# A fused vision-tower layer on one core: seven zero products behind LN1's variance, weight products behind the first convolution, batch 1's input rows held for the convolution's weights, and TensorE's lane count read later

## The chip, the cores and the metric

The kernel runs on one core of one Trainium2 chip. The metric is the device time of one launch in microseconds (us). The kernel before took 100.24 us (median of three runs, 99.98 to 102.52). One execution was also recorded by the hardware profiler: it took 99.58 us, of which the span from the first to the last recorded instruction is 97.7 us. All times inside the kernel come from that execution. What changes is mostly the order of instructions on TensorE (PE), one wait on the queue of SyncE (SP), and the order of copies on VectorE (DVE). ScalarE (ACT) and GpSimd (POOL) keep their programs.

## The reference

Input x has 2 batches of 64 channels x 128 time steps x 64 series. Three stages follow each other.

```
# token stage: patches of 16 steps, stride 8, real FFT, one linear map
h = rfft(patches(x)) @ W.T                      # 2 batches x 1024 tokens x 64
# attention stage (a selective scan), on LN1(h)
x_int, res = split(LN1(h) @ W_in)               # 128 + 128 wide
xc   = silu(conv4(x_int) + conv_b)              # causal, depthwise, 4 taps
dl, Bm, Cm = split(xc @ W_x, [16, 80])
delta = softplus(dl @ W_dt + b_dt)
e    = exp(sum of later delta * A);  s = cumsum(delta*u*B*e) / (e + 1e-12)
h = h + ((sum_n s*C + u*D) * silu(res)) @ W_out
# feed-forward stage, on LN2(h): 64 groups of 32 tokens, each with one of 16 experts
f = relu(LN2(h) @ Wi.T + bi)
for l in 0, 1: f = relu(f @ Ws[l].T + bs[l] + f @ Wr[l, route].T + br[l, route] + f)
out = h + f @ Wo.T + bo
```

## The kernel before, in words

Each engine has its own program, written out by hand as a list of steps. The steps of different engines are tied together by semaphores alone, so on each engine the written order is the order of execution. The two batches are called 0 and 1, and each batch's 1024 tokens are cut into two halves of 512 columns.

The transfers. SP issues, in this order, the DFT constants and half of the token weights, batch 0's input rows (`load_x`, L267, eight transfers of 256 KB of which ACT issues two), the constants of LN1 (L284), the first half of batch 1's rows (`load_x(1, 0)`, four transfers), the shared expert weights (L286), the weights `wi` and `won` of the feed-forward stage (L288, L289), two blocks of 512 KB of expert weights with four route numbers read into registers after each (`routes`, L279), a third block, the second half of batch 1's rows (`load_x(1, 1)`), batch 1's last time step (L300), and the fourth block of expert weights. POOL issues, once 12 route numbers are in its registers and batch 0's first rows have landed, the convolution's inputs `w_in2` and `taps` (both on semaphore `s_convw`, L330, L331), then `cb`, the identity matrix and other constants (`s_const`, L333, L334), and smaller weights. Later SP and POOL each copy 32 of the 64 groups' expert weights, 128 KB each, from `wexp` to `wsel` (L305, L380), once all eight blocks of four experts have been transposed (`s_exa` at 8).

The work of batch 0 on PE: `tokens` (L658, token products of the rows), `centered` (L698) and `variance` (L705) for LN1, then `attn_weights` (L674, a transpose that needs the identity matrix, `s_const`), three products of a tile of zeros (`keep_warm`, L924), `conv` (L717, four taps on two halves, from `w_conv`, which DVE makes at L1044 out of `w_in2` and `taps`, and from the normalised tokens `xn`, L1097), `residual` (L728, the gate branch), `delta_weights` (L683, `wdt` times the transposed part of `wx`), `ffn_weights` (L678, L679, transposes of `wi` and `won`, which need `s_wio`), and `delta` (L736), which needs `wdelta`, DVE's copy of the result of L683 (L1074). Then `first_in` (L742), two blocks of `experts` (L918, transposes of expert weights that POOL has added the shared weights to at L358), `tokens(1, 0)`, two more blocks, `tokens(1, 1)`, which waits for `s_x11a` and `s_x11b`, and batch 1's LN1.

The lane count. `ends_in_out(0)` (L756 to L759) counts in how many channels the scan's fast form is safe. DVE casts the count to a number (`counted`, L1162). PE, ACT and DVE each read it into a register (`lanes_of`, L764 on PE) and run the general form of the scan only if it is under 256 (`general`, L768). In the profiled execution no instruction of the general form appears.

The functions that the change touches, and what calls them, follow.

Of the kernel before, what the change touches and what calls it, by code (L numbers as in the profile page):

```python
# [25 lines left out]
HL = L // 2  # L26
# [9 lines left out]
def tower(nc, x, tok_w, w_in, conv_k, conv_b, w_x, w_dt, b_dt, a_log, d_par, w_out,  # L36
# [5 lines left out]
    with ctx:  # L42
# [151 lines left out]
        ld = {n: sem(n) for n in names_load}  # L194
# [66 lines left out]
        def _(sp):  # L261
# [5 lines left out]
            def load_x(b, k):  # L267

                for g in range(2):
                    for h in range(2):  # L270
                        load_pairs(sp, b, k, h, g)
# [10 lines left out]
                load_pairs(sp, 0, 0, 0, g)  # L282
            load_x(0, 1)
            sp.dma_start(cst[:, C_CC:C_DFT], const[:, C_CC:C_DFT]).then_inc(ld["s_ln1c"], 16)  # L284
            load_x(1, 0)
            sp.dma_start(wsh[:, :, :], ws.rearrange("l s h d -> h (l s) d")).then_inc(ld["s_ws"], 16)  # L286
            for k in range(2):
# [344 lines left out]
        def _(pe):  # L632
# [38 lines left out]
            def attn_weights():  # L671
                pe.wait_ge(ld["s_const"], 32)
                pe.wait_ge(ld["s_attw"], 48)
                nc.tensor.transpose(ps[1][1][0:RK, 0:DI], wx[:, 0:RK], ident).then_inc(s_wtr, 1)  # L674

            def ffn_weights():
                pe.wait_ge(ld["s_wio"], 48)
                nc.tensor.transpose(ps[1][1][:, 512:512 + HID], wi2[:, :, :], ident)  # L678
                nc.tensor.transpose(ps[1][1][:, 640:640 + DM], won[:, :], cst[0:DM, C_ID:C_ID + DM]).then_inc(s_ftr, 1)  # L679

            def delta_weights():
                pe.wait_ge(s_wtrc, 1)
                mm(ps[1][1][:, 384:384 + DI], wxT[:, :], wdt[:, :], start=True, stop=True).then_inc(s_wd, 1)  # L683
# [18 lines left out]
            def variance(part, nth):  # L702
                b = nth // 3
                pe.wait_ge(s_sq, nth)
                mm(part(ps[b][0]), c_bd, part(slot(b, K0)), start=True, stop=True).then_inc(s_var, 1)  # L705

            def conv(b):

                pe.wait_ge(s_wconv, 1)
                pe.wait_ge(s_xn, b + 2)  # L710
                if b == 1:
                    pe.wait_ge(s_exa, 5)
                for k in reversed(range(KC)):
                    if k == KC - 2:
                        pe.wait_ge(s_halo, b + 1)
                    for c in range(2):
                        last = mm(half(ps[b][1], c), w_conv[64 * c:64 * c + 64, k, :],  # L717
                                  xn[b][64 * c:64 * c + 64, k:k + HL], start=k == KC - 1, stop=k == 0)
                last.then_inc(s_xc, 1)

            def residual(b):

                pe.wait_ge(s_xn, b + 2)
                if b == 1:
                    pe.wait_ge(s_exa, 7)
                for c in range(2):
                    rows = slice(64 * c, 64 * c + 64)
                    last = mm(half(ps[b][0], c), w_in2[rows, DI:2 * DI], xn[b][rows, KC - 1:KC - 1 + HL],  # L728
                              start=True, stop=True)
                last.then_inc(s_res, 1)  # L730

            def delta(b, c):

                pe.wait_ge(s_prep, 1)
                pe.wait_ge(s_u, back(b, c))
                mm(half(ps[b][1], c), wdelta[:, :], half(u[b], c), start=True, stop=True).then_inc(s_dz, 1)  # L736
# [25 lines left out]
            def lanes_of(b):  # L762
                pe.wait_ge(s_flag, b + 1)
                return pe.value_load(count[0:1, b:b + 1], min_val=0, max_val=256)  # L764

            def general(b, lanes):

                with pe.If(lanes < 256):  # L768
                    pe.wait_ge(s_m, 2 * b + 2)
                    with pe.Fori(1, NS) as n:  # L770
                        pe.wait_ge(g_cp[b], n * 3)
                        pe.wait_ge(g_y[b], n)
                        halves(ps[b][1], bc(wcur[:, 0:1], [DI, 128]), u[b]).then_inc(g_B[b], 1)
                        pe.wait_ge(g_w[b], n)
                        halves(ps[b][1], bc(wcur[:, 1:2], [DI, 128]), u[b]).then_inc(g_C[b], 1)
# [145 lines left out]
            def keep_warm(n, bank):  # L921

                for _ in range(n):
                    mm(bank, warm[:, 0:128], warm[:, :], start=True, stop=True)  # L924
# [10 lines left out]
            centered(0, 1)  # L935
            variance(first, 1)
            variance(second, 2)
            attn_weights()
            keep_warm(3, ps[1][0][:, 0:HL])
            conv(0)  # L940
            residual(0)
            delta_weights()
            ffn_weights()
            delta(0, 1)
            delta(0, 0)
            first_in(0)
# [6 lines left out]
            tokens_last(1)  # L953
            ends_in_out(0)
            centered(1)
            lanes = lanes_of(0)
            experts(4)
            variance(whole, 3)
            experts(5)
            first_out(0)  # L960
            experts(6)
            experts(7)
            general(0, lanes)
            conv(1)
            residual(1)
            delta(1, 1)
            delta(1, 0)
            first_in(1)
# [46 lines left out]
        def _(dve):  # L1015
# [274 lines left out]
            halo(0)  # L1290
            attn_weights()
            out_weights()
            delta_weights()
            ffn_weights()
            routes()
            first_in(0, 0)
            first_in(0, 1)
# [114 lines left out]
```

## Time and profile before

| | before |
|---|---|
| median of three runs | 100.24 us (99.98 to 102.52) |
| profiled execution | 99.58 us, its span 97.7 us |
| mean granted TensorE clock | 0.973 of full |
| busy: PE / DVE / ACT / POOL | 88% / 56% / 57% / 42% of the span |
| moved by DMA | 16.87 MB, 173 GB/s over the span |

"Busy" is the time in which an engine executes something that is recorded; a wait is not busy. The chain of waits is followed back from the last instruction: at each step to the thing that released it, or to the instruction before it on its engine. Time to landing of a transfer runs from the start of its issue to its last semaphore update. "issue" is time in which an engine waited for nothing that the profile shows. A line number names the line of the kernel that issued the instruction, and a line can be that of a helper.

### The profile page before, as it was taken

How to read it: one execution, taken by the hardware profiler on the slowest of the kernel's cores; microseconds unless marked ns; L12 is line 12 of the kernel's file. 1: busy time of each engine (PE TensorE's matmuls, PEld its weight loads, DVE VectorE, ACT ScalarE, POOL GpSimd, SP SyncE). 2: the span in 40 equal slices, each digit the busy share in tenths (PEclk: the TensorE clock that was granted, in tenths of full speed). 3: DMA queues.
4: the chain of work that ended last, by engine and by line, in shares of the span. 5: the costliest groups of instructions: out<-in, count | busy, mean ns of one | idle time of the engine just before them, and what ended most of it. 6: DMA issues, size and time to landing. Idle time of an engine off the chain costs nothing.

```text
span 97.7 us, 1958 instructions
## 1 busy us (share of the span) xinstructions
PE 86.4 (88%) x601; PEld 46.0 (47%) x601; DVE 55.2 (56%) x116; ACT 55.5 (57%) x95; POOL 40.8 (42%) x67
## 2 busy tenths in 40 slices
PE   5999996783999999998799999679889999999980
PEld 1376542341444464544554343216378525379670
DVE  2005220307301999999938866999998823245260
ACT  0133021263707999897799499958895427533400
POOL 3000099998059782083000899998940000000000
PEclk9999999999589999999999999999999999999996
DMA  1899999999999999200000699999998756302304
GB/s 32 188 215 207 201 197 186 207 251 185 225 306 209 174 187 179 69 0 0 3 0 0 216 318 315 315 317 319 319 311 278 240 185 211 107 7 47 67 3 107
DMA packets 24265, 16.87 MB, mean 173 GB/s; under 512 B 5963, under 2 KB 23054, under 8 KB 24254
## 3 DMA queue, kind: packets, MB, share of 16 engines
q1 hardware_dynamic: 19894, 11.02, 53.2%
q0 software_dynamic: 2080, 4.88, 16.7%
q10 hardware_dynamic: 2280, 0.84, 4.9%
q8 instruction: 5, 0.08, 0.3%
q14 instruction: 6, 0.05, 0.2%
HBM read 7.82 MB, written 0.52 MB: 85 GB/s over the span
## 4 chain that ended last, share of the span: by engine, by line
PE 54%; ACT 14%; DMA 13%; POOLq 6%; issue 5%; POOL 3%; DVE 1%; ACTq 1%
PE ps L717 9%; DMA cst<-shape_constants 9%; PE ps L658 7%; PE ps L860 6%; POOLq L322 6%; PE ps L918 4%; DMA rid<-in_L_ffn_route_id 4%; PE ps L748 4%; PE ps L825 2%; PE ps L831 2%; PE ps L879 2%; PE ps L736 2%; PE ps L742 2%; PE ps L869 2%; ACT xs L475 1%
## 5 line engine op out<-in xcount | busy, mean ns | idle before, releaser
L380 POOL DMA_DIRECT2D wsel<-wexp x32 | 17.2, 537 | 10.1 <-issue 9.7
L658 PE MATMUL ps<-xs,weff 128*128 128x512 f32 x32 | 14.5, 596 | 0.9 <-DMA xs<-in_x 0.9
L358 POOL TENSOR_TENSOR wrn<-wrn,wsh 128x512 f32<-128x512 f32 x8 | 10.7, 1336 | 6.7 <-DMA wrn<-in_L_ffn_Wr 6.3
L658 PEld LDWEIGHTS ps<-xs,weff 128*128 128x128 f32 x32 | 5.8, 190 | 7.6 <-issue 5.7
L924 PE MATMUL ps<-warm 128*128 128x512 bf16 x24 | 8.3, 510 | 1.2 <-DVE warm L1026 1.2
L717 PE MATMUL ps<-xn,w_conv 64*128 64x512 f32 x32 | 8.7, 689 | 0.0
L860 PE MATMUL ps<-wsel,xs 128*32 128x128 f32 x256 | 8.0, 274 | 0.4 <-ACT xs L542 0.3
L860 PEld LDWEIGHTS ps<-wsel,xs 128*32 128x32 f32 x256 | 6.7, 110 | 1.9 <-ACT xs L542 1.3
L546 ACT ACTIVATE xs<-ps 128x512 f32<-128x512 f32 x8 | 4.7, 594 | 4.8 <-PE ps L860 4.8
L1254 DVE COPY xs<-ps 128x512 f32<-128x512 f32 x6 | 4.1, 690 | 5.2 <-PE ps L869 5.1
L440 ACT ACTIVATE tok<-ps 64x512 f32<-64x512 f32 x3 | 3.1, 1032 | 5.3 <-PE ps L658 5.2
L717 PEld LDWEIGHTS ps<-xn,w_conv 64*128 64x128 f32 x32 | 3.4, 220 | 4.6 <-issue 4.6
L869 PE MATMUL ps<-cst,xs 128*128 128x128 f32 x32 | 5.1, 282 | 0.5 <-ACT xs L546 0.4
L918 PEld LDWEIGHTS ps<-cst,wrn 128*128 128x128 f32 x32 | 3.7, 141 | 3.8 <-issue 3.8
L320 POOL DMA_DIRECT2D w_in<-in_L_attn_W_in x2 | 1.1, 536 | 10.4 <-issue 10.4
L465 ACT ACTIVATE u<-ps,cb 128x512 f32<-128x512 f32 x4 | 2.5, 683 | 4.5 <-PE ps L717 4.5
L918 PE MATMUL ps<-cst,wrn 128*128 128x128 f32 x32 | 4.3, 273 | 0.8 <-issue 0.8
L924 PEld LDWEIGHTS ps<-warm 128*128 128x128 bf16 x24 | 2.8, 122 | 4.7 <-issue 2.5
L1156 DVE TENSOR_TENSOR_SCAN xs<-onecol,xs 128x512 f32<-128x512 f32 x4 | 4.9, 1237 | 0.0
L869 PEld LDWEIGHTS ps<-cst,xs 128*128 128x128 f32 x32 | 3.4, 141 | 2.8 <-issue 1.6
L1038 DVE COPY weff<-ps 64x256 f32<-64x256 f32 x2 | 0.9, 428 | 6.9 <-PE ps L647 6.8
L427 ACT ACTIVATE wexp<-ps 128x512 f32<-128x512 f32 x8 | 4.5, 585 | 0.3 <-PE ps L918 0.3
(158 smaller groups left out, 171.0 us busy)
## 6 DMA issues: line engine op xcount, KB each, us to landing
wsel<-wexp SPq DMA_DIRECT2D x32, 128.0 KB, 3.2
wsel<-wexp POOLq DMA_DIRECT2D x32, 128.0 KB, 4.0
xs<-in_x SPq DMA_DIRECT2D x14, 256.0 KB, 8.9
wrn<-in_L_ffn_Wr SPq DMA_DIRECT2D x4, 512.0 KB, 8.4
xs<-in_x ACTq DMA_DIRECT2D x2, 256.0 KB, 5.8
out_tokens<-xs SPq DMA_DIRECT2D x4, 128.0 KB, 2.0
taps<-in_L_attn_conv_k POOLq DMA_DIRECT2D x1, 256.0 KB, 9.0
cst<-shape_constants POOLq DMA_DIRECT2D x1, 160.0 KB, 8.5
```

The lines of the kernel that those rows point to most:

```text
L322: return {g: pool.value_load(rid[0:1, g:g + 1], min_val=0, max_val=NE - 1) for g in groups}
L358: pool.tensor_tensor(wrn[:, l, e:e + 4, :], wrn[:, l, e:e + 4, :], bc(wsh[:, l:l + 1, :], [HID, 4, HID]), ALU.add).then_inc(s_pre, 1)
L380: pool.dma_start(wsel[:, g:g + 1, :, :], wexp[:, bass.ds(picked[g], 1), :, :]).then_inc(s_selp[g // 32][g // 16 % 2], 16)
L427: act.activation(wexp[:, e:e + 4, l, :], experts_to(k).rearrange("p (e h) -> p e h", h=HID), ACT.Copy).then_inc(s_exa, 1)
L546: act.activation(half(slot(b, K1), c), layer_of(b, c), ACT.Relu).then_inc(s_r1 if l == 0 else s_r2, 1)
L658: last = mm(half(ps[b][0], k), weff[:, q, :, :], xs[:, b, 8 * k:8 * k + 8, V * q:V * q + V], start=q == 0, stop=q == 3)
L717: last = mm(half(ps[b][1], c), w_conv[64 * c:64 * c + 64, k, :], xn[b][64 * c:64 * c + 64, k:k + HL], start=k == KC - 1, stop=k == 0)
L860: last = mm(to[GT * k:GT * k + GT, 128 * i:128 * i + 128], h[:, t:t + GT], wsel[:, g0 + per * i + k, l, :], start=False, stop=True, skip_g ...
L869: last = nc.tensor.transpose(ps[b][1][:, cols], slot(b, K1)[:, cols], ident)
L918: last = nc.tensor.transpose(experts_to(k)[:, 128 * i:128 * i + 128], wrn[:, l, e + i, :], ident)
L924: mm(bank, warm[:, 0:128], warm[:, :], start=True, stop=True)
L1156: v.tensor_tensor_scan(half(w, c), bc(onecol[:, 0:1], [128, HL]), half(w, c), 0.0 if c == 0 else w[:, HL - 1:HL], ALU.mult, ALU.add).then_ ...
```

## The change

Four things change.

1. SP waits, after LN1's constants and before batch 1's first rows, until both halves of `w_in2` and the `taps` have landed (`s_convw` at 48).
2. On PE, `keep_warm` stands right behind the second `variance` and has seven products instead of three. `conv(0)` follows it. `attn_weights` comes behind `conv(0)`, and `ffn_weights` comes ahead of `delta_weights`.
3. On PE, `lanes_of(0)` and `general(0, lanes)` move from the two sides of batch 1's LN1 and of four expert blocks to a place behind `residual(1)`.
4. On DVE, `ffn_weights` comes ahead of `delta_weights`, as on PE.

```diff
@@ -282,6 +282,7 @@
                 load_pairs(sp, 0, 0, 0, g)
             load_x(0, 1)
             sp.dma_start(cst[:, C_CC:C_DFT], const[:, C_CC:C_DFT]).then_inc(ld["s_ln1c"], 16)
+            sp.wait_ge(ld["s_convw"], 48)
             load_x(1, 0)
@@ -935,12 +936,12 @@
             variance(first, 1)
             variance(second, 2)
+            keep_warm(7, ps[1][0][:, 0:HL])
+            conv(0)
             attn_weights()
-            keep_warm(3, ps[1][0][:, 0:HL])
-            conv(0)
             residual(0)
+            ffn_weights()
             delta_weights()
-            ffn_weights()
             delta(0, 1)
@@ -953,16 +954,16 @@
             ends_in_out(0)
             centered(1)
-            lanes = lanes_of(0)
             experts(4)
             variance(whole, 3)
             experts(5)
             first_out(0)
             experts(6)
             experts(7)
-            general(0, lanes)
             conv(1)
             residual(1)
+            lanes = lanes_of(0)
+            general(0, lanes)
             delta(1, 1)
@@ -1290,8 +1291,8 @@
             attn_weights()
             out_weights()
+            ffn_weights()
             delta_weights()
-            ffn_weights()
             routes()
```

PE's instructions from LN1 of batch 0 to the first delta product, before (rows 6 to 15 of its list):

```order
L698 MATMUL ps<-tok,cst 64x256 x4
L705 MATMUL ps<-xs,cst 128x256 x2
L674 MATMUL ps<-cst,wx 16x128
L924 MATMUL ps<-warm 128x512 x3
L717 MATMUL ps<-xn,w_conv 128x512 x8
L728 MATMUL ps<-xn,w_in 128x512 x2
L683 MATMUL ps<-wdt,wxT 128x128
L678 MATMUL ps<-cst,wi 128x128
L679 MATMUL ps<-cst,won 128x64
L736 MATMUL ps<-u,wdelta 128x512 x2
```

and the same stretch in the changed kernel, whose line numbers are one higher:

```order
L699 MATMUL ps<-tok,cst 64x256 x4
L706 MATMUL ps<-xs,cst 128x256 x2
L925 MATMUL ps<-warm 128x512 x7
L718 MATMUL ps<-xn,w_conv 128x512 x8
L675 MATMUL ps<-cst,wx 16x128
L729 MATMUL ps<-xn,w_in 128x512 x2
L679 MATMUL ps<-cst,wi 128x128
L680 MATMUL ps<-cst,won 128x64
L684 MATMUL ps<-wdt,wxT 128x128
L737 MATMUL ps<-u,wdelta 128x512 x2
```

The transpose of `wx` has moved from ahead of the zero products to behind the convolution, and the transposes of `wi` and `won` now stand between the residual and the product that `wdelta` is made of.

PE's instructions of batch 1's LN1 up to its first delta product in the changed kernel:

```order
L699 MATMUL ps<-tok,cst 64x512 x2
L919 MATMUL ps<-cst,wrn 128x128 x4
L706 MATMUL ps<-xs,cst 128x512
L919 MATMUL ps<-cst,wrn 128x128 x4
L749 MATMUL ps<-u,wx 128x512 x2
L919 MATMUL ps<-cst,wrn 128x128 x8
L718 MATMUL ps<-xn,w_conv 128x512 x8
L729 MATMUL ps<-xn,w_in 128x512 x2
L765 TENSOR_LOAD count
L765 ISA x2
L769 COMPARE_AND_BRANCH
```

Before, the load of the count (L764 there) stood between the first and the second of these rows, and the compare and branch ahead of L717.

## Rows read from the trace of the kernel before

**Rows 1.** The profile's page: PE's clock and DMA's busy share in 40 slices.
```profile
PEclk9999999999589999999999999999999999999996
DMA  1899999999999999200000699999998756302304
```

**Rows 2.** The chain of waits: start in us, us, what.
```profile
23.64 0.28 PE ps L674
23.92 0.97 PE ps L924 x3
24.90 4.95 PE ps L717 x16
29.85 0.86 PE ps L728 x4
...
31.59 1.92 PE ps L736 x4
...
40.40 3.44 PE ps L658 x8
...
46.23 0.79 issue
...
51.54 3.66 PE ps L717 x16
```

**Rows 3.** Two stretches: length, busy of PE, PEld, DVE, ACT, POOL, clock, DMA, GB/s.
```profile
21.60:23.60 2.00, 0.01 (x1) 0.00 (x0) 1.08 (x3) 1.28 (x4) 1.86 (x3) 1.00 1.14 225
...
24.80:27.50 2.70, 2.70 (x7) 1.19 (x8) 0.63 (x3) 1.79 (x3) 0.72 (x1) 0.50 1.19 253
```

**Rows 4.** Timeline, 22 to 24 us: start, us, engine, line, what, idle before.
```profile
22.49 0.69 DVE L1044 TENSOR_TENSOR w_conv<-w_in,taps 128x512 f32<-128x512 f32 x1 [3.05 <-DMA taps<-in_L_attn_conv_k]
22.53 0.42 ACT L458 ACTIVATE xs<-xs 128x256 f32<-128x256 f32 x1
...
23.21 0.76 DVE L1097 TENSOR_TENSOR xn<-ps,xs 128x256 f32<-128x256 f32 x2
```

**Rows 5.** Timeline, where transfers are issued.
```profile
8.62 1.39 SPq L284 DMA_DIRECT2D cst<-shape_constants  x1
...
13.42 0.57 POOL L320 DMA_DIRECT2D taps<-in_L_attn_conv_k  x1
...
18.13 0.50 SPq L289 DMA_DIRECT2D won<-in_L_ffn_Wo  x1
18.67 7.64 SPq L275 DMA_DIRECT2D wrn<-in_L_ffn_Wr  x3
```

**Rows 6.** Line L255: ns min/median/max, first and last start us.
```profile
L255 SPq DMA_DIRECT2D xs<-in_x x14: 595/1212/2278, 2.0 to 30.2; - x14
```

**Rows 7.** DMA issues near 9, 13.5, 18.3 and 30.3 us: KB each, us to landing.
```profile
cst<-shape_constants SPq DMA_DIRECT2D x1, 96.0 KB, 9.0
...
taps<-in_L_attn_conv_k POOLq DMA_DIRECT2D x1, 256.0 KB, 9.0
...
won<-in_L_ffn_Wo SPq DMA_DIRECT2D x1, 32.0 KB, 9.1
...
xs<-in_x SPq DMA_DIRECT2D x1, 256.0 KB, 9.8
```

**Rows 8.** Timeline, DVE's copies of two transposed weights.
```profile
31.63 0.29 DVE L1054 COPY wiT<-ps 128x128 f32<-128x128 f32 x1 [0.18 <-PE ps L679]
31.83 0.21 DVE L1055 COPY woT<-ps 128x64 f32<-128x64 f32 x1
```

**Rows 9.** Line L764: ns min/median/max, first and last start us.
```profile
L764 PEldq TENSOR_LOAD <-count x2: 488/726/963, 45.9 to 68.8; - x2
```

**Rows 10.** SP's last wsel issues, and PE's product that needs the last group.
```profile
80.69 2.44 SPq L305 DMA_DIRECT2D wsel<-wexp  x4
...
wsel<-wexp SPq DMA_DIRECT2D x2, 128.0 KB, 2.0
...
86.56 1.08 PE L860 MATMUL ps<-wsel,xs 128*32 128x128 f32 x32
```

## The prediction, made before the changed kernel had run

> **What bounds the kernel now.** I read the page first, then the chain of waits, then the stretches in which the chain has something other than back-to-back PE work, and last the transfers that such a stretch waits for. On the page PE's clock has one dip inside the kernel, in the 11th and 12th slice, and the DMA engines are full from the third slice to the sixteenth, up to about 39 us [rows 1]. From 23.64 to 50 and beyond the chain is PE's own work, one piece behind the other. So the question is where PE starts late, runs slowly, or is held by its own program.
>
> The chain gives three such places. First, the transpose of `wx` starts at 23.64 and the convolution only behind it and three zero products, at 24.90 [rows 2], although the convolution needs neither. Second, in the 2.00 us from 21.60 PE is busy for 0.01 us. After that the granted clock is down: 0.50 of full (1.2 GHz) from 24.80 to 27.50 [rows 3], and back at full (2.4 GHz) in the 13th slice [rows 1]. The same 16 convolution records take 4.95 us in batch 0 and 3.66 us in batch 1 [rows 2]. Third, at 46.23 PE has 0.79 us of "issue" [rows 2]: PE's first load of the lane count starts at 45.9 and takes 0.49 to 0.96 us [rows 9], and the expert block behind it has to wait for it.
>
> **The change part by part.**
>
> *Conv(0) starts earlier.* It now needs `xn` and `w_conv` alone. ACT's last exponential of LN1 ends at 22.95, and DVE normalises in two steps of 0.38 us, which before had to follow `w_conv`, 22.49 to 23.18 [rows 4]. If the taps land before about 22 us, `w_conv` is out of the way, the first half is normalised while ACT works on the second, and `xn` is ready at 22.95 + 0.4 = 23.4. Conv(0) then starts at 23.4 instead of 24.90: 1.5 us. If the taps land as before, it is 24.0 (0.9 us).
>
> *It runs at the full clock.* Seven zero products at 0.21 to 0.32 us (three took 0.97 across the falling clock, so 0.32 each [rows 2]; at the full clock an estimate from this is 0.21, if most of the 0.97 was at the lower level, and I take 0.21) fill 21.6 to 23.1. What is left idle is 0.3 us, not 2.0. I take the full clock: 3.66 us for 4.95, gain 1.29, conv(0) ends at 27.06. These zero products themselves lie beside the norm and cost nothing while they end before 23.4; at 0.32 us each they would end at 23.85 and cost 0.4.
>
> *Steps behind it.* Transpose of `wx` 0.28 and residual 0.86 [rows 2] end at 28.2, against 30.71: 2.5 us gained. Now comes the first new wait. The transposes of `wi` and `won` need the transfer that was issued at 18.13 and landed 9.1 us later, at 27.2 [rows 5, 7]. Before, PE came to it at 31.1. With the hold it lands L later, where L is the delay of everything on SP's queue. At L = 1.2 it is there at 28.4; 0.46 us for both transposes and 0.41 us for the delta weights bring PE to 29.3. DVE now copies `wiT` and `woT` (0.29 + 0.21) ahead of `wdelta` [rows 8], which is as large as `wiT`, so `wdelta` is ready at about 29.75 and delta starts at 29.8 instead of 31.59 [rows 2]: **1.8 us** gained at this point. DVE's own later steps move with `wdelta`, by somewhat more.
>
> *The hold, L.* The taps' issue starts at 13.42 and they land 9.0 us later, at 22.4 [rows 5, 7]. Transfers of 32 to 256 KB of SP and POOL alike take 9 to 10 us [rows 7], where 128 KB late in the kernel take 2.0 [rows 10]. So I read these 9 us as waiting behind what was issued earlier, batch 1's rows among it. SP's last transfer ahead of them is the 96 KB of constants, issued at 8.62, landed at 17.6 [rows 5, 7]. Behind it come 128 KB of `w_in2` and 256 KB of taps; at some 200 GB/s (225 and 253 in the two stretches [rows 3], less for the small packets here) that is 1.9 us, so the hold ends near 19.5 and not at 22.4. POOL's other transfers (280 KB) cover another 1.4 us, in which SP's first rows start. Bytes are not lost but for holes: I estimate 0.3 us there. SP then no longer has 9 us of backlog, and its reads of route numbers show: from 18.67 three expert blocks took 7.64 us of queue time, of which some 2 us each stand behind two of them [rows 5]; they may leave up to 1 us of hole each. This gives L = 0.3 to 2.3, and I take 1.2, near the middle, as no row shows a hole of this kind. On the low side L could even be a little negative, as fewer transfers interleave.
>
> A rule of the Trainium skill speaks against this reading. The rows show similar waits on both queues [rows 7]. "DMA: Bandwidth & Descriptors", section "Queues, rings and completion order", says that each DMA engine goes round-robin between the queues that have work, a packet at a time. By it the taps would not wait for SP's backlog but share with it. That would leave the hold longer and L larger, which is the slower rival below.
>
> *The second new wait.* PE's `tokens(1, 1)` starts at 40.40 and needs the last 256 KB of batch 1's rows at its half, 42.1 [rows 2]. That transfer is issued at 30.2 and takes 9.8 us, so it landed at 40.0 [rows 6, 7]: slack 2.1. With PE 1.8 earlier and the rows L later, the gain behind this point is the smaller of 1.8 and 2.1 - L: with L = 1.2 it is **0.9 us**. So L decides how much of the first gain survives.
>
> *The count read later.* PE goes from `centered(1)` straight to an expert block. The variance product then waits for ACT's square instead, and by the steps that follow conv(1) starts 0.7 to 0.8 us earlier; I take **0.75**. At its new place the count has been ready for some 9 us. The second count's load starts at 68.8 [rows 9], while PE is in the middle of products, and does not show in the chain as a gap of its own, so I cost the new place at nothing: the cover is conv(1) and the residual, 4.5 us of issued products. Without cover it costs the 0.79 us again, ahead of delta(1, 1).
>
> *What ends later things.* The `wsel` copies start when the eighth expert block is transposed. The last four are issued from 80.69 to 83.1 and land 2.0 us after issue, 85 or so, and are needed at 86.56 [rows 10]. The expert blocks move forward by 0.9 + 0.36 = 1.3 us, the products by 1.65, so 1.5 us of slack shrinks to about 1.1: no wait.
>
> **Sum.** 0.9 + 0.75 = 1.65 us. The profiled execution took 99.58, so its like would take 97.9. The median of the runs shown, 100.24, lies 0.66 above it, so I forecast **98.6 us**.
>
> **The rivals.**
>
> *A. The forecast* (L of 0.6 to 2.0): 0.1 to 1.5 us of the first gain and 0.75 behind it, 98.0 to 99.4. Chance 0.43.
>
> *B. Batch 1's last rows are not late* (L up to 0.3). Then 1.8 + 0.75 = 2.55 us are gained: 97.7. For it: the DMA engines are full up to 39 us [rows 1], so there is work to fill a hole with. Against it: SP's register reads. Chance 0.25.
>
> *C. Slower: the hold starves the DMA engines.* If the taps do not wait for SP's backlog but for their own queue, the hold ends at about 21.5. POOL's transfers need 3.3 us behind 17.6, so from 20.9 nothing is left, and batch 1's rows, issued at 21.5, come 2 us later (the 2.0 us of [rows 10]): 2.6 us of hole, with 1.0 for the register reads L = 3.6. `tokens(1, 1)` then ends 1.5 us later than before, the late count gives 0.75 back, and the time is 101.0. It decides from L = 2.85 on. Chance 0.14.
>
> *D. The clock falls in spite of the zero products*, since the work from 18.7 to 21.6 is thin too. Conv(0) takes 4.95, ends at 28.35, and delta starts 0.5 us earlier than before. Batch 1's rows then are in time, and 0.5 + 0.75 gives 99.0. Chance 0.08.
>
> *E. The count costs the same behind residual(1)*: 0.75 is paid back on the way to delta and to DVE's products: 99.3. Chance 0.07. What is left, 0.03, is something I don't see.
>
> **How the numbers follow.** The predicted time is that of A, 98.6. The range 97.2 to 100.8 takes in A, B, D, E and the lower part of C. A change of 2%, about what a measurement of this kernel can tell from none, is 98.24 and 102.24. Under 98.24 lie nearly all of B (0.23) and about a third of A (0.15): faster 0.38. Over 102.24 lies only a C with L near 5: 0.03. The rest, 0.59, is within 2%.
>
> **What the changed profile would show.** The clock row without its dip, or with (D). The chain: conv(0) at 23.4 for 3.7 us, if `w_conv` is made by 22 us. The taps' landing: near 19.5, against 21.5 or more in C. A wait of PE for `wi` or `won` of no more than 0.5 us. In `tokens(1, 1)` a wait of PE for `in_x` of about 0.9 us: none means B, over 2.5 us means C. No "issue" ahead of the fifth expert block, and none behind residual(1). The prediction is wrong as a whole if L is over 2.85, or if PE waits in a place that I did not name, as for POOL's expert sums, which need expert blocks that are late too.

## The result and the profile after

The changed kernel takes **101.23 us** (median of 4 runs, 100.13 to 102.41), the kernel before, on the same chip, 100.11 (4 runs, 99.69 to 102.52). The ratio is 1.0152, with an interval of 1.0079 to 1.0225. The forecast was 98.6 with a range of 97.2 to 100.8, so it was wrong in its sign, and the time lies outside its range. The profiled execution of after took 102.41 us, with a span of 100.5. The ratios here and below leave out executions more than 1.5% above the fastest of the same kernel (the profiled ones of after and of e9 are among them), so they can differ from the ratio of two medians, and a fall of the clock that makes an execution that long does not count in them.

The page of after, clock and DMA's share in 40 slices, then GB/s; it answers to [rows 1]:

```profile
PEclk9999999999999999998599999999999999999999
DMA  1999999549999999400000599999997566401304
GB/s 31 190 190 203 201 192 206 118 80 224 201 273 248 249 198 211 110 3 0 3 0 0 166 315 309 316 316 316 315 316 243 171 209 208 160 3 28 83 3 104
```

The clock's dip in the 11th and 12th slice is gone, but there is one in the 19th and 20th. In the 8th and 9th slice DMA has a hole: 118 and 80 GB/s where its neighbours have 200.

The chain of waits of after (start us, us, what), against [rows 2]:

```profile
13.84 5.55 DMA taps<-in_L_attn_conv_k
19.40 0.59 SPq L255
...
24.40 6.00 DMA won<-in_L_ffn_Wo
30.45 0.33 PE ps L679
...
31.78 1.98 PE ps L737 x4
...
45.30 1.14 DVE tok L1083 x2
...
53.77 3.66 PE ps L718 x16
```

The chain now runs through the hold: the taps, then SP's issues, then `won`, for which PE waits. Delta starts at 31.78, where it started at 31.59. Before, the chain was PE alone from 23.64 to past 50. Now DVE stands in it at 45.30, and conv(1) starts 2.2 us later than before.

Two stretches of after (length, busy of PE, PEld, DVE, ACT, POOL, clock, DMA, GB/s):

```profile
17.60:22.50 4.90, 4.17 (x19) 2.33 (x20) 1.66 (x4) 1.80 (x5) 4.67 (x9) 1.00 0.52 95
...
47.00:50.50 3.50, 3.50 (x10) 1.45 (x7) 3.23 (x9) 1.93 (x4) 0.00 (x0) 0.53 0.01 2
```

and the first of them in the trace of before:

```profile
17.60:22.50 4.90, 3.28 (x17) 1.67 (x15) 0.92 (x4) 2.71 (x7) 4.60 (x10) 1.00 1.12 230
```

While SP is held and until its rows flow, DMA moves 95 GB/s instead of 230. Over 4.9 us that is 0.66 MB less, or 2.9 us at 230 GB/s. Two more traces of the same kernel, taken in the experiments, have 101 and 102 GB/s there. Finer stretches of after show when bytes flow again:

```profile
19.00:19.50 0.50, 0.50 (x4) 0.23 (x2) 0.02 (x1) 0.02 (x1) 0.50 (x2) 1.00 0.28 58
...
21.00:21.50 0.50, 0.40 (x5) 0.07 (x1) 0.17 (x1) 0.50 (x2) 0.50 (x1) 1.00 0.01 4
...
22.00:22.50 0.50, 0.50 (x4) 0.35 (x3) 0.00 (x0) 0.34 (x1) 0.42 (x2) 1.00 0.76 200
```

The rate has fallen before the hold ends at 19.40, and SP's first transfer behind it moves nothing to speak of until 21.5, 2.1 us after the start of its issue. Its landing was at 24.3, 4.9 us after it. Further on, PE had nothing to do for 1.24 us at 45.3, and the granted clock is then 0.53 (1.2 GHz) from 47.0 to 50.5.

SP's queue and PE in the trace of after:

```profile
19.40 3.29 SPq L255 DMA_DIRECT2D xs<-in_x  x4
...
24.40 0.50 SPq L290 DMA_DIRECT2D won<-in_L_ffn_Wo  x1
...
24.50 3.71 PE L718 MATMUL ps<-xn,w_conv 64*128 64x512 f32 x16 [0.43 <-DVE xn L1098]
...
30.45 0.33 PE L679 MATMUL ps<-cst,wi 128*128 128x128 f32 x1 [0.98 <-DMA won<-in_L_ffn_Wo]
```

Against [rows 5], `won` is issued 6.3 us later, and since it takes 6.0 us and not 9.1 [rows 7] it lands at 30.4, 3.2 us later. Now POOL and DVE, which the chain of before did not name. First after:

```profile
32.20 10.85 POOL L359 TENSOR_TENSOR wrn<-wrn,wsh 128x512 f32<-128x512 f32 x6 [2.84 <-DMA wrn<-in_L_ffn_Wr]
...
40.44 1.47 DVE L1142 SCALAR_TENSOR_TENSOR xs<-xs,bdt 128x512 f32<-128x512 f32 x1
41.95 1.64 DVE L1149 TENSOR_TENSOR xs<-xs 128x512 f32<-128x512 f32 x1
43.52 1.75 DVE L1142 SCALAR_TENSOR_TENSOR xs<-xs,bdt 128x512 f32<-128x512 f32 x1
```

then before:

```profile
28.43 5.30 POOL L358 TENSOR_TENSOR wrn<-wrn,wsh 128x512 f32<-128x512 f32 x4 [1.03 <-DMA wrn<-in_L_ffn_Wr]
...
40.50 0.74 DVE L1141 SCALAR_TENSOR_TENSOR xs<-xs,bdt 128x512 f32<-128x512 f32 x1
41.27 0.69 DVE L1148 TENSOR_TENSOR xs<-xs 128x512 f32<-128x512 f32 x1
41.88 1.76 DVE L1141 SCALAR_TENSOR_TENSOR xs<-xs,bdt 128x512 f32<-128x512 f32 x1
```

POOL's eight sums of expert blocks start 3.8 us later, and so run beside DVE's steps: the same three DVE instructions take 4.86 us instead of 3.19. The third is long in both, as in both POOL adds beside it. POOL's sums slow down as well, from 1336 ns to 1670 on average.

**A table of three stretches.** Since an execution's first 25 us vary by up to 2 us, I compare traces by the first record of conv(0), of conv(1), and the end of the span:

| kernel | conv(0) at | to conv(1) | to the end |
|---|---|---|---|
| before | 24.83 | 26.63 | 46.3 |
| before, another execution (e9) | 24.70 | 27.37 | 46.3 |
| after | 24.50 | 29.20 | 46.8 |
| after, second trace (e11) | 24.11 | 26.38 | 47.7 |
| after, third trace (e16) | 24.43 | 27.70 | 46.7 |
| after without POOL's last reads (e13) | 23.98 | 27.35 | 46.3 |
| after without the hold (e15) | 24.34 | 25.72 | 46.3 |
| after without the hold, first trace (e1) | 23.82 | 25.72 | 47.1 |

The three traces of after have 0.7 to 3.5 us more than those without the hold in the second stretch, and up to 1.4 us more in the third, where the trace of e1 is long as well. So in these traces more of the loss lies ahead of conv(1) than behind it, and how much in each varies.

### The profile page after: what moved, and what is told of

It is laid out like the page before. It is cut to its first block, busy times and chain, and to the rows that moved or that the text cites. A ratio compares the mean times of both kernels' runs of the same rounds, so it can differ in the third digit from the quotient of the medians.

```text
span 100.5 us, 1966 instructions
## 1 busy us (share of the span) xinstructions
PE 87.7 (87%) x605; PEld 46.0 (46%) x605; DVE 56.9 (57%) x116; ACT 55.5 (55%) x95; POOL 43.4 (43%) x67
## 4 chain that ended last, share of the span: by engine, by line
PE 38%; DMA 16%; ACT 15%; issue 9%; DVE 8%; POOLq 6%; SPq 5%; POOL 1%; ACTq 1%; DVEq 0%
DMA won<-in_L_ffn_Wo 6%; PE ps L861 6%; POOLq L323 6%; DMA taps<-in_L_attn_conv_k 6%; DMA rid<-in_L_ffn_route_id 4%; PE ps L718 4%; PE ps L749 3%; SPq L255 3%; PE ps L919 2%; DVE xs L1142 2%; PE ps L826 2%; PE ps L832 2%; PE ps L880 2%; PE ps L737 2%; PE ps L743 2%
## 5 line engine op out<-in xcount | busy, mean ns | idle before, releaser
L359 POOL TENSOR_TENSOR wrn<-wrn,wsh 128x512 f32<-128x512 f32 x8 | 13.4, 1670 | 3.7 <-DMA wrn<-in_L_ffn_Wr 3.2
L925 PE MATMUL ps<-warm 128*128 128x512 bf16 x28 | 8.9, 478 | 1.2 <-DVE warm L1027 1.2
L718 PE MATMUL ps<-xn,w_conv 64*128 64x512 f32 x32 | 7.4, 600 | 0.4 <-DVE xn L1098 0.4
L919 PE MATMUL ps<-cst,wrn 128*128 128x128 f32 x32 | 4.9, 295 | 0.0
L1142 DVE SCALAR_TENSOR_TENSOR xs<-xs,bdt 128x512 f32<-128x512 f32 x4 | 4.7, 1178 | 0.0
```

Source lines behind the costliest of these rows:

```text
L359: pool.tensor_tensor(wrn[:, l, e:e + 4, :], wrn[:, l, e:e + 4, :], bc(wsh[:, l:l + 1, :], [HID, 4, HID]), ALU.add).then_inc(s_pre, 1)
L919: last = nc.tensor.transpose(experts_to(k)[:, 128 * i:128 * i + 128], wrn[:, l, e + i, :], ident)
L1142: v.scalar_tensor_tensor(q, half(slot(b, K0), c), bdt[:, 0:1], q, ALU.add, ALU.mult).then_inc(s_w, 1)
```

## The experiments

Each of the five groups of experiments had its own executions of the kernel before beside it, with medians of 100.12, 99.93, 99.81, 99.85 and 100.06 us, and each ratio is to those. A group has one heading below. Only e15 stands under two: its times belong to the group of e13 to e16.

### Which part costs: e1 to e4

e1 is after without the wait; e2 is before with the wait alone:

```diff
             sp.dma_start(cst[:, C_CC:C_DFT], const[:, C_CC:C_DFT]).then_inc(ld["s_ln1c"], 16)
-            sp.wait_ge(ld["s_convw"], 48)
             load_x(1, 0)
```

> The changed kernel without SP's wait for the convolution's weights; everything else of the change stays. Theory H (the hold costs all of it, because everything on SP's queue lands later): the sum of the other parts is left. The taps land near 22.4 us, conv(0) starts near 24.0 and ends near 27.7 at the full clock, delta starts near 30.2 instead of 31.59, and the count gives 0.75: ratio 0.975 to 0.985 against the kernel before. Rival P (the order on PE or the later count is what costs): 1.00 to 1.015, with a gap that is not a transfer.

> The kernel before with nothing but SP's wait for the convolution's weights. Theory H: the taps land near 19.5, but the identity matrix and all else of PE's order stay, so PE gains up to 1 us ahead of the convolution; the expert weights land 2 to 4 us later. If the loss comes from POOL's sums of expert weights that then run beside DVE's scan (theory C), DVE's L1141 and L1148 at 38 to 45 us take 1.5 to 1.8 us each instead of 0.7, and the ratio is 1.01 to 1.04, more than for the whole change. If only late transfers cost (rival T), L1141 and L1148 stay at 0.7 us and the ratio is 0.99 to 1.01.

e3 is before with the count read later, e4 before with the products and weights moved on PE and DVE:

```diff
-            lanes = lanes_of(0)
...
-            general(0, lanes)
             conv(1)
             residual(1)
+            lanes = lanes_of(0)
+            general(0, lanes)
```

> The kernel before with the read of the lane count and the general form moved behind residual(1), nothing else. If the read was a cost of 0.79 us at its old place and is covered at the new one: ratio 0.990 to 0.995, and no issue gap ahead of L918 at 46 us. Rival: it costs the same ahead of delta(1, 1), or the variance product's wait for ACT takes its place: 0.997 to 1.003.

> The kernel before with seven zero products, the convolution ahead of the weight products, and the order of the transposes of wi and won, on PE and DVE; no hold and the count read at its old place. Theory: conv(0) runs at the full clock and delta starts 1.2 to 1.6 us earlier, the expert weights land as before, ratio 0.983 to 0.990. Rival: PE then runs into the landing of batch 1's last rows (40.0 us) or into DVE's chain, and the ratio is 0.992 to 1.0.

Measured, as ratio to before: e1 0.9961 [0.9907, 1.0015], e2 1.0134 [1.0087, 1.0182], e3 0.9966 [0.9923, 1.0009], e4 0.9985 [0.9934, 1.0035]. The hold is the loss: with it alone the kernel is 1.3% slower, and the change without it is at 0.4% less than before, not told from nothing, where 1.5 to 2.5% were expected. Neither of the two parts that were to gain 0.75 us or more is told apart from no change. The medians over all executions are further apart than that in e1 (98.74 us against 100.12) and closer in e2 (100.74 against 100.12). In the trace of e2 DVE's first two steps of the three above take 1.47 and 1.65 us, as in after, and PE waits 0.65 us for POOL's sum ahead of an expert block, at 34.92.

### Is it the expert sums? e5 to e8

e5 (after) and e6 (before) let POOL add only 8 of 128 columns, so their outputs are not the kernel's; e7 is before with the sums held back by a wait that has nothing to do with DMA:

```diff
-                pool.tensor_tensor(wrn[:, l, e:e + 4, :], wrn[:, l, e:e + 4, :], bc(wsh[:, l:l + 1, :], ...
+                pool.tensor_tensor(wrn[:, l, e:e + 4, 0:8], wrn[:, l, e:e + 4, 0:8], bc(wsh[:, l:l + 1, 0:8], ...
```

```diff
+            pool.wait_ge(s_dz, 1)
             (ahead of POOL's loop over the expert blocks)
```

> The changed kernel with POOL's eight sums of expert weights cut to 8 of 128 columns each, so that the shared weights are added to a sixteenth of the expert weights only: the transfers stay as late as they are, but POOL no longer works beside DVE. Theory C (the hold pushes POOL's sums into DVE's scan steps, and both slow each other): DVE's L1142 and L1149 take 0.7 us each, batch 1's LN1 starts at about 44 us instead of 46.6, and the kernel is 2 to 4% faster than the changed one, ratio 0.97 to 0.99 against the kernel before. Theory T (late transfers alone): DVE's steps may get short, but the ratio stays over 1.005.

> The kernel before with the same cut of POOL's sums, as the measure for it: two of DVE's steps were stretched there (1.67 for 1.22, 1.76 for 0.74), so theory C expects 0.5 to 1.5 us, ratio 0.985 to 0.995. If the changed kernel with the cut is then within 1% of this one, the transfers' lateness costs nothing by itself; if it stays 1.5% above, lateness is the cost and theory C falls.

> The kernel before with one wait on POOL: the sums of expert weights start behind batch 0's first delta product (some 32.4 us) instead of at 28.4. No transfer moves. Theory C: the loss of the hold comes back without the hold, DVE's steps between 38 and 45 us are stretched as in the changed kernel, ratio 1.005 to 1.02. Theory T: no transfer is late, ratio 1.00.

Measured: e5 0.9936 [0.9816, 1.0055], e6 0.9935 [0.9843, 1.0028]. With light sums the held kernel is no longer slower than before, nor than e6, but the intervals are wide: they hold a cost of 1% as well as none. e7 took 102.09 us (median of 6; 99.94 to 103.02) against 99.93 (median of 11; 98.36 to 101.74). Its times are too far apart for a ratio, so the size of its loss stays open. The second and third of DVE's three steps in the trace of e5 (the first takes 0.74 us), and DVE's and POOL's steps in that of e7:

```profile
41.51 0.69 DVE L1149 TENSOR_TENSOR xs<-xs 128x512 f32<-128x512 f32 x1
42.12 0.74 DVE L1142 SCALAR_TENSOR_TENSOR xs<-xs,bdt 128x512 f32<-128x512 f32 x1
```

```profile
39.45 1.47 DVE L1142 SCALAR_TENSOR_TENSOR xs<-xs,bdt 128x512 f32<-128x512 f32 x1
40.95 1.65 DVE L1149 TENSOR_TENSOR xs<-xs 128x512 f32<-128x512 f32 x1
42.52 1.75 DVE L1142 SCALAR_TENSOR_TENSOR xs<-xs,bdt 128x512 f32<-128x512 f32 x1
...
31.24 14.15 POOL L358 TENSOR_TENSOR wrn<-wrn,wsh 128x512 f32<-128x512 f32 x8 [3.96 <-PE ps L737]
56.26 6.05 POOL L381 DMA_DIRECT2D wsel<-wexp  x11 [10.87 <-ACT wexp L428]
```

With the hold and light sums all three are short; without the hold and with late sums all three are as in after, to 0.01 us. So it is POOL's sums running at that time that lengthen these steps. In e7, batch 1's rows landed at 39.1 and `won` was in time, and still its fastest execution (99.94) is slower than the four fastest of before beside it (98.36 to 99.48). That points to a loss from late sums alone. It does not say how much of the hold's loss this is, nor which path it takes: in e7 POOL's copies are late too, at 56.26.

The traces look as if POOL and DVE took turns: DVE's extra time is 0.73 to 1.02 us, at most the length of one sum (1.27). The Trainium skill, "SBUF — State Buffer", section "SBUF: two separate sides", says that a VectorE instruction with two SBUF inputs and a GpSimd instruction that reads SBUF share one port pair as an exclusive lock, and the later one blocks until the earlier has finished. The three steps agree with it: two SBUF inputs each, and an addition of up to one sum.

e8 gives SP, behind the hold, the expert blocks before batch 1's rows:

```diff
-            load_x(1, 0)
             (behind the wait)
...
+            load_experts(1)
+            load_x(1, 0)
```

> The changed kernel, hold included, with the shared weights, wi, won and the first two expert blocks issued ahead of the first half of batch 1's rows. The hole in the DMA engines of some 2 us stays, but wi and won land at 25 to 26 us, ahead of PE's need, and POOL's sums start at 27 to 28. Theory C: most of the loss is gone, ratio 0.98 to 1.00. Rival: batch 1's first rows now land at 31 to 34 and the second at 42, and PE waits there instead: 1.00 to 1.01.

Measured 100.95 (98.34 to 101.85) against 99.93 (98.36 to 101.74), too far apart for a ratio: a recovery is neither shown nor excluded. In its trace `won` landed at 24.7 and the sums started at 28.2, but now batch 1's last rows landed at 42.9 and the last expert block at 44.4. The hole in DMA is still there, only something else is late. DVE's three steps are short here (0.74, 0.69 and 0.75 us), and POOL's copies start at 56.6 all the same.

### Clock, chance and the zero products: e9 to e12

e9 is the kernel before once more, e11 the changed one. e10 puts six zero products into PE's wait of batch 1's LN1; e12 is before with seven zero products behind the variance instead of three behind the transpose:

```diff
+            pe.wait_ge(s_exa, 3)
+            keep_warm(6, half(ps[1][1], 1))
             centered(1)
```

> The kernel before once more, for a second trace of it. The trace that the prediction used has the clock at 0.50 from 24.1 to 27.5 us. If that dip is a chance of the execution, this trace may lack it: conv(0) then takes 3.7 us, delta starts near 30.2 us, as in the kernel without the hold, and the 1.3 us that the prediction put on the clock are not there to be gained. If it is a constant of this order, conv(0) takes 5.0 us again.

> The changed kernel with six zero products more, into a bank that is free, between ends_in_out(0) and centered(1), where PE waited 1.24 us for DVE and the clock then fell to 0.50 from 47.2 to 50.6. If the clock's fall is a consequence of that gap: no dip, batch 1's variance product takes 1.0 instead of 1.9 us, and the kernel is 1 to 1.5 us faster than the changed one. Rival (the wait for DVE alone costs): the dip goes and the time stays within 0.5%, or the products delay centered(1).

> The changed kernel once more, beside the kernel before on one chip. Theory C expects DVE's and POOL's stretched steps again (2 of POOL's sums at 2.0 us or more, three of DVE's SBUF steps at 1.4 us or more between 36 and 45 us), since they come from where the sums lie; ratio 1.01 to 1.02. If they are a chance of one execution, they are gone and the ratio is within 0.5%.

> The kernel before with the zero products alone changed: seven right behind the second variance product and none behind the transpose of wx. If they keep the clock up, conv(0) takes 3.7 us in every trace, the slow executions of the kernel before get rare, and the ratio is 0.985 to 0.995. If the clock mostly stays up without them (chance dip), it is 0.995 to 1.00.

Measured: e9 101.0 us (98.32 to 102.06; it is the kernel before itself, so no ratio), e10 1.0081 [0.9922, 1.024], e11 1.0066 [0.9968, 1.0165], e12 0.9955 [0.9856, 1.0053]. The chain of e9 is this:

```profile
24.77 3.63 PE ps L717 x16
...
30.14 1.91 PE ps L736 x4
...
44.83 1.11 issue
```

The same kernel, same idle stretch ahead of conv(0), and conv(0) runs at the full clock, in 3.63 us instead of 4.95. The granted clock falls at 46.0 instead, behind 1.11 us of "issue". So the dip of [rows 3] is not in every execution. It is not a single accident either. Five traces have PE idle for 1.7 to 2.0 us ahead of the transpose of `wx`: before, e3, e6, e7 and e9. In e3 and e6 the clock falls there too:

```profile
25.47 4.57 PE L717 MATMUL ps<-xn,w_conv 64*128 64x512 f32 x16
```

```profile
25.80 5.19 PE L717 MATMUL ps<-xn,w_conv 64*128 64x512 f32 x16
```

In e7, as in e9, conv(0) takes 3.7 us. In all fourteen traces of kernels with the seven zero products it takes 3.7 us. So the zero products may well keep this dip away. That they do is not shown, and neither is what it would be worth in the median. e10 took the dip at 47 away and had another at 33.5; as e11 and e16 have none at 47 without its six products, it proved nothing.

### What the late sums delay: e13 to e16

POOL reads 16 route numbers into registers behind its last sum, then issues its share of the `wsel` copies. e13 is after with those reads left out (POOL uses its first 16 numbers again, so part of the copies fetch other experts). e14 is after without the hold and with four of the reads moved ahead of the last sums; e15 is e1 again, e16 is after again:

```diff
-            picked.update(routes(pool_groups[16:32]))
+            for i in range(16, 32):
+                picked[pool_groups[i]] = picked[pool_groups[i - 16]]
```

```diff
+                if k == 5:
+                    picked.update(routes(pool_groups[16:20]))
-            picked.update(routes(pool_groups[16:32]))
+            picked.update(routes(pool_groups[20:32]))
```

> The changed kernel with the last 16 of POOL's route numbers not read: POOL copies the experts of its first 16 groups for the last 16 as well, so that part of the output uses wrong experts. In the second trace of the changed kernel POOL's last sum ends at 46.4, its reads end at 55.5, its copies start there although all expert blocks are ready at 51.8, and PE stands 1.55 us for wsel at 70.9. Theory R (the hold's second cost runs over POOL: sums late, reads late, copies late): POOL's copies start at the last expert block, no wait for wsel, ratio 0.985 to 1.00 against the kernel before, 1 to 2% better than the changed kernel of the same call. Theory C alone (only DVE's stretched steps cost): no more than 0.3% better than the changed kernel.

> The changed kernel without the hold, and with four of POOL's last 16 route numbers read behind the sixth sum, where POOL waits 2.4 us for the fourth expert block, instead of behind the eighth. POOL's copies can start 2.2 us earlier, at the last expert block. If POOL's start is what keeps the rest of the gain away: 0.5 to 1% better than without the hold alone, 0.985 to 0.99 against the kernel before. If PE never waits for wsel there: the same as without the hold, 0.99 to 0.997.

> The changed kernel without the hold once more, as the measure for the one before on the same chip: 0.985 to 1.00 by its first result (0.9961).

> The changed kernel on the same chip as the three before, for its ratio with more rounds: 1.005 to 1.02 by the two results so far. The hold alone then is the difference to the kernel without it, 1 to 2%.

Measured: e16 **1.0195** [1.0134, 1.0257], e13 **1.0055** [0.9992, 1.0119], e15 **0.9981** [0.9942, 1.002], e14 0.9975 [0.993, 1.0019]. The hold costs 2.1% (e16 against e15); without the reads 1.4% of it is gone. Of the first figure the medians say nearly the same (100.79 and 98.58 us). Of the second they do not: e13's median is 100.32, its twelve executions spread from 98.64 to 104.35, and by the medians only 0.5% is gone. POOL's copies in e11, PE's wait there, and the chain:

```profile
42.97 3.39 POOL L359 TENSOR_TENSOR wrn<-wrn,wsh 128x512 f32<-128x512 f32 x2 [0.84 <-DMA wrn<-in_L_ffn_Wr]
56.17 6.05 POOL L381 DMA_DIRECT2D wsel<-wexp  x11 [9.82 <-issue]
...
72.46 1.08 PE L861 MATMUL ps<-wsel,xs 128*32 128x128 f32 x32 [1.55 <-DMA wsel<-wexp]
...
67.74 4.59 DMA wsel<-wexp
```

The sums end at 46.36, the reads follow for 9.2 us, and only at 56.2 does POOL copy, although SP had issued its first copy at 51.8. From there the chain is POOL's own row of copies, one per 0.55 us, up to a product that waits 1.55 us. In e16 and in the first trace of after the last copies, SP's, were late instead:

```profile
87.66 1.08 PE L861 MATMUL ps<-wsel,xs 128*32 128x128 f32 x32 [0.31 <-issue]
```

```profile
89.37 1.08 PE L861 MATMUL ps<-wsel,xs 128*32 128x128 f32 x32 [0.45 <-issue]
```

The copies behind these two landed at 87.6 and 89.3, the products come right behind them. In before the same product (at 86.56) had 2 us to spare: its copies landed at 84.6 [rows 10]. That is the third stretch of the table: 0.4 to 1.4 us more than 46.3. A single trace without the hold can have such a wait too: in e1 it is 0.63 us, ahead of the same product. In e13 POOL's copies start at 53.2, and the third stretch is 46.3 again; its second stretch, 27.35, is still 1.6 longer than that of e15:

```profile
43.04 2.61 POOL L359 TENSOR_TENSOR wrn<-wrn,wsh 128x512 f32<-128x512 f32 x2 [1.24 <-DMA wrn<-in_L_ffn_Wr]
53.18 9.33 POOL L382 DMA_DIRECT2D wsel<-wexp  x17 [7.53 <-ACT wexp L429]
```

In e16, 2.0 of the 2.4 us that its trace has more than that of e15 in the table lie ahead of conv(1), where POOL's reads and copies are not on the way. There its chain goes through batch 1's last rows, which landed at 42.2, and through a step of DVE beside POOL's last sums:

```profile
42.24 2.00 PE ps L659 x4
...
45.42 1.58 DVE xs L1149
...
48.05 1.13 PE ps L706 x2
```

That step takes 0.69 us in e15, and PE waits 0.84 us ahead of the last of these lines. These are single traces. By the ratios the reads carry the larger part of the loss, by the traces of e16 and e13 the stretch ahead of conv(1) does. Which it is stays open, and so does how the part ahead of conv(1) splits between the rows and DVE's longer steps.

### Is the early convolution worth anything? e15, e17 and e18

e17 is e15 with `delta_weights` ahead of `ffn_weights` again, on PE and DVE; e18 is e17 with the split reads of e14.

```diff
             residual(0)
-            ffn_weights()
             delta_weights()
+            ffn_weights()
             delta(0, 1)
```

> The changed kernel without the hold, and with delta_weights ahead of ffn_weights again on PE and DVE. In the traces without the hold delta starts at 30.05 to 30.6 although conv(0) ends at 27.5 to 28.0, because two transposes on PE and two copies on DVE stand ahead of wdelta; the kernel before, whose conv(0) ended at 28.4 at the full clock, started delta at 30.07. If that order ate the gain of the earlier convolution: delta 0.5 to 0.7 us earlier, ratio 0.99 to 0.995. If DVE's chain or the wsel copies bind behind it: 0.996 to 1.00, as without the hold.

> The same with four of POOL's last 16 route numbers read behind its sixth sum. If POOL's late copies bind once PE is earlier, this is 0.3 to 0.8% better than the kernel before it in this call, 0.985 to 0.992; if SP's copies or DVE bind, the two are alike.

Measured: e17 0.9993 [0.9887, 1.0098], e18 0.9943 [0.9878, 1.0008]. No version beats the kernel before by more than its interval; e18 (median 98.37) and e14 (98.39) are the lowest. The chain of e15 shows where the early convolution goes:

```profile
24.34 3.70 PE ps L717 x16
28.04 0.22 PE ps L674
...
28.29 0.28 DVE wxT L1049
...
28.98 0.81 DVE wout L1061
...
29.81 0.29 DVE wiT L1054
...
30.23 0.29 DVE wdelta L1074
...
30.57 1.98 PE ps L736 x4
```

Between the end of conv(0) and delta stand 2.5 us, and the chain leaves PE for them. `wx` is transposed only behind conv(0), so all that DVE has behind `wxT` in its program waits as well: three small steps, the 0.81 us of `wout`, and the copies of `wiT` and `woT`. In e9 (the kernel before), where `wx` is transposed ahead of the convolution, conv(0) ends at 28.40 and delta starts at 30.14, so 1.7 us lie between; in e17 it is 2.1. e15's conv(0) ends 0.36 us sooner than e9's, and its delta starts 0.43 us later. The third stretch is 47.4 in e17 and 46.3 in e18, where the reads are split.

## Why the prediction was wrong, by its own steps

- **The end of the hold: right.** Forecast 19.5, measured 19.40 (18.7 in e11, 19.4 in e16). The taps take 5.55 us once SP issues nothing behind them, and took 9.0 before [rows 7]. The longer hold, to 21.5, which I had drawn from the round-robin rule of the Trainium skill ("DMA: Bandwidth & Descriptors", section "Queues, rings and completion order"), did not come. That does not speak against the rule: the taps get faster without SP's rows beside them whether they had waited behind these or shared with them.
- **What the hold costs in DMA: this step failed first.** I put the hole at 0.3 us and L at 1.2, up to 2.3. DMA moved 95 GB/s over 4.9 us where it had moved 230, a hole of 2.9 us, and `won` came L = 3.2 us later (2.3 in e11 and in e16, the top of my range). The hole runs on behind the hold: SP's rows are issued from 19.40, but bytes flow only from 21.5, and the first landing is 4.9 us after its issue. I had let POOL's other transfers cover 1.4 us of this at 200 GB/s; between 19 and 21 us DMA moved 24 to 58 GB/s. Before, the time between an issue and its bytes did not show, as the queue had other work; here nothing hid it.
- **Conv(0) at 23.4: right in size.** It came at 24.50, but LN1's variance had started at 21.43 instead of 20.48, as this execution was late from its start. From variance to conv(0) it is 3.07 us, before 4.35: 1.3 gained of the 1.5 forecast.
- **The clock, 1.29 us: a term of some executions only.** I took one execution's dip for the kernel's. Three of five traces with that idle stretch have it (before, e3, e6), e7 and e9 do not. With the zero products conv(0) ran at the full clock in all traces, as forecast. The gain against an execution without the dip is nothing. The seven zero products by themselves are 0.9955 [0.9856, 1.0053].
- **Steps behind conv(0): the price was wrong.** I took the transpose behind conv(0) for its 0.28 us on PE, and `wdelta` at 0.5 us of DVE time. The queue behind `wxT` on DVE was not counted. Without the hold delta starts at 30.57 (e15), 30.05 (e1); before 31.5 with the dip, 30.1 without it. Of the 1.8 us nothing is left beside a trace of before without the dip.
- **`won`'s wait, forecast at most 0.5:** 0.98 us in after. Its place was right, its size was L's.
- **Batch 1's rows:** the slack of 2.1 us was about right. They landed at 41.7, 41.2 and 42.2 (after, e11, e16), 1.2 to 2.2 later than before [rows 7], and PE waited for them in e16 alone.
- **The count, 0.75 us: right in its place, its size not told from nothing.** The "issue" ahead of the fifth expert block is gone, and none appears behind residual(1). e3 measures 0.34%, with an interval from 0.77% gained to 0.09% lost. The step freed is partly given to the variance that PE then waits for, and in the held kernel to DVE's `tok`.
- **What ends later, "no wait": this step failed too.** I checked only whether `wsel` could start with the eighth expert block. SP's half does, but so late in after and e16 that PE waits 0.45 and 0.31 us for its last copies. POOL's half starts 9.4 us behind its last sum, because of 16 register reads, and in e11 PE waits 1.55 us for it. By the ratios the hold costs 2.1% with the reads and 0.7% without (e16 and e13 against e15); by the medians the reads are worth 0.5%.
- **POOL's sums beside DVE: put at nothing, without a reason.** In the prediction's last sentence POOL's expert sums are named as a wait that I did not work out. Late sums do more than that: DVE's three steps take 4.86 us for 3.19 in after, and a step of DVE beside them stands in the chain of e16. They should have been a rival.
- **The rivals.** C had the direction, and a hole of about its size. It put it down to a hold until 21.5, and let it decide at PE's `tokens(1, 1)` alone; the hold ended at 19.4, and PE's wait there was 0.47 us in e16 and none to speak of in after and e11. By my own sign, "none means B", these two traces would have pointed to the rival that gains most: I had looked for the loss in that one place. D and E did not happen in the places they named. B, rows not late, is what e15 shows: it was to give 97.7, and gives 0.9981 [0.9942, 1.002] of before, since the early delta and, against executions without the dip, the 1.29 us were missing. Its median over all executions, 98.58 against 99.85, is nearer to that forecast.

Put together from the runs, the change without the hold is 0.9981 of before and the hold adds 0.021: 1.019. Measured for the changed kernel were 1.0152, 1.0195 and 1.0066 [0.9968, 1.0165] in its three groups of executions. That the hold is the cause is shown (e1, e2, e15 with e16). That the late sums lengthen DVE's steps is shown by e5 and e7, and that POOL's reads delay its copies by e11 and e13. Not shown is how the loss splits between these two, the late rows and `won`, and why the traces of after put it in different stretches. I did not try the reads wholly ahead of the sums, nor a hold that ends before the taps have landed.

## What to carry over

Do not price a hold of a DMA queue by when it ends: a queue restarted empty pays the time from issue to bytes in the open, here 2.1 us, and everything behind it in the queue moves. Its first landing came 4.9 us after its issue. For each late transfer follow its reader's engine to the end of that engine's program, including its register reads: POOL, on no chain of before in this stretch, was on those of e2 and e11, once its sums of expert blocks came 2.7 to 3.8 us late. And look at more than one execution of the same kernel before a clock dip becomes a term: here three of the five traces with the same gap had it.

## What the runs showed of the hardware

- **The granted clock falls at different places in executions of one kernel:** before at 24.1 us in one and at 46.0 in another; after at 47.2 in one, and in e11 and e16 nowhere between 12 and 96 us. Ahead of these three falls PE had been idle for 2.0, 1.1 and 1.2 us, but such a gap need not be followed by one: in e9 PE is idle for 2.02 us ahead of the transpose of `wx`, and conv(0) runs at the full clock (2.4 GHz), in 3.7 us. In before, e3 and e6 the clock falls to 0.50 (1.2 GHz) behind the same gap, and conv(0) takes 5.0, 4.6 and 5.2 us.
- **DVE's steps with two SBUF inputs and POOL's additions in SBUF slow each other:** 0.74 to 1.47 and 1.75, 0.69 to 1.65 us on DVE (e5 against e7), 1.27 to 2.12 on POOL (shortest and longest sum of e7).
- **Reading a number into a register on POOL's queue takes 0.55 us:** in before the first of 16 such loads starts at 44.8 and the last at 53.0. Before, after and e15 have 9.35, 9.36 and 9.37 us between the last sum and the first copy.
- **What SP's queue holds lengthens a transfer of POOL's queue:** the 256 KB of taps took 9.0 us beside SP's backlog [rows 7], and 5.5, 4.8 and 5.6 us (after, e11, e16) with SP held. Whether they wait behind SP's transfers or share the DMA engines with them these runs do not tell apart.
